# RWKV attention and a mixture of experts: x by channel, row statistics on two engines, weight halves from the raw weights

## The diff under test

- The host hands over x also transposed (by channel), and the mixes, decay and first as columns, and b1 as columns. x of a chunk is loaded by channel with its previous time step (257 columns); the transposes of x, of the constants and of b1 on TensorE go away. The halves are formed from SBUF, in one instruction of 4 x 257 columns on each engine after chunk 0.
- The halves of a weight matrix come from the raw weights: ScalarE writes the upper half with a scale for each channel, VectorE the lower half by one scalar_tensor_tensor, in four parts of 256 columns; the scaled copies on VectorE and GpSimd go away.
- The residual is four scalar_tensor_tensor of 256 columns that also give the row sums; ScalarE takes the mean and four Squares with accumulated sums. The last chunk keeps bn_stats. x1 is normalised one step later, after the exponentials.
- The opening steps have another order: chunk 0's x is issued from ScalarE's queue, Wk right after one small transfer, k of chunk 0 starts on the first channel half, and ScalarE in step 0 does the inverse before the next gates.

```diff
+        def load_turned(sp, c):
+            skip = 1 if c.number == 0 else 0
+            for b in range(B):
+                sp.dma_start(xt[c.slot][:, :, b, skip:TC + 1],
+                             xT[b].rearrange("(c p) t -> p c t", p=P)[:, :, c.number * TC - 1 + skip:(c.number + 1) * TC]).then_inc(xt_in[c.slot], 16)
...
-            load_chunk(sp, xin[0], x, plain(0), xin_in[0])
-            for n, row in enumerate([...mix_k, mix_v, mix_r, decay, first...]):
-                sp.dma_start(const_rows[n * CC:(n + 1) * CC, :], row).then_inc(consts_in, 16)
+            sp.dma_start(consts_c[:], columns).then_inc(consts_in, 16)
             load_matrix(0, wkT)
             load_matrix(1, wvT)
             load_matrix(2, wrT)
+            load_turned(sp, plain(1))
...
-            pool.wait_ge(setup_dve, 2)
-            scale_matrix(pool, 1)
...
-            scale_matrix(pool, 2)
...
             def spread_of(c):
+                    pool.wait_ge(squared, c.upto(J))
+                    pool.tensor_scalar(var_e[:], sum_2[:], 1.0 / C, EPS, ALU.mult, ALU.add).then_inc(vare_done, 1)
...
                 if i.exists:
                     split_piece(i)
+                    if late.exists:
+                        spread_of(late)
...
-            idle_products(6, vr_ps[0][:])
+            idle_products(16, vr_ps[0][:])
...
+                    if c.number == 0 and mat == 0 and oc == 0 and n % (len(terms) // CC) == 0:
+                        pe.wait_ge(w_lo, 2 * (cc + 1))
+                        pe.wait_ge(*((first_xl, cc + 1) if cc < CC - 1 else (xl_done, 1)))
...
-                    if (i + 2).exists:
-                        transpose_x(i + 2)
...
             def upper_weights(n):
-                act.wait_ge(scaled[n], 2 * CC)
-                act.activation(wq[:, n, :, 0, :, :], wscaled_of(n), ACT.Copy).then_inc(w_hi, 1)
+                act.wait_ge(weights_in[n], 16)
+                for cc, a, factor in parts():
+                    act.activation(wq[:, n, a, 0, cc, :], raw_matrix(n, cc), ACT.Identity,
+                                   scale=factor[:, n, cc:cc + 1]).then_inc(w_hi, 1)
...
-                for cc in range(CC):
-                    act.activation(xh[c.slot][:, cc, :, 1:TC + 1], xT_ps[:, cc, :].rearrange("p (b t) -> p b t", b=B),
-                                   ACT.Copy).then_inc(xh_done, 1)
+                act.activation(xh[c.slot][:].rearrange("p c b t -> p (c b) t")[:, :, 0:TC + 1],
+                               xt[c.slot][:].rearrange("p c b t -> p (c b) t")[:, :, 0:TC + 1], ACT.Copy).then_inc(xh_done, 1)
...
+            def square_rows(c):
+                act.wait_ge(res_done, c.upto(RES))
+                after(act, rstd_done, (c - 1).upto(1))
+                act.activation(neg_mean[:], sum_1[:], ACT.Copy, scale=-1.0 / C).then_inc(mean_done, 1)
+                act.wait_ge(mean_done, c.upto(1))
+                for j in range(J):
+                    after(act, squared, c.number * J + j)
+                    act.activation(squares[:], xres[c.slot][:, j // TH, j % TH, :], ACT.Square, bias=neg_mean[:, j:j + 1],
+                                   accum_out=sum_2[:, j:j + 1]).then_inc(squared, 1)
...
                 if i.exists:
-                    exponents(i)
                     if i.number == 0:
                         copy_v(i, 1)
+                    exponents(i)
+                if (i - 2).exists:
+                    normalise_x1(i - 2)
...
+                if i.number == 0:
+                    upper_halves(i + 2)
+                    inverse(i)
+                    act.preload_act_table(ACT.Sigmoid)
+                    gates(i + 1)
+                    act.preload_act_table(ACT.Exp)
...
-                if (i - 1).exists:
-                    normalise_x1(i - 1)
+                if (i - 1).exists and i.number < NCH:
+                    square_rows(i - 1)
...
             def lower_weights(n):
-                dve.wait_ge(w_hi, n + 1)
-                dve.tensor_tensor(wq[:, n, :, 1, :, :], wscaled_of(n), wq[:, n, :, 0, :, :].bitcast(F32), ALU.subtract).then_inc(w_lo, 1)
+                for part, (cc, a, factor) in enumerate(parts()):
+                    dve.wait_ge(w_hi, 2 * CC * n + part + 1)
+                    dve.scalar_tensor_tensor(out=wq[:, n, a, 1, cc, :], in0=raw_matrix(n, cc), scalar=factor[:, n, cc:cc + 1],
+                                             in1=wq[:, n, a, 0, cc, :].bitcast(F32), op0=ALU.mult, op1=ALU.subtract).then_inc(w_lo, 1)
...
-                dve.tensor_tensor(xres[c.slot][:, b], wo_bank(c, b), xres[c.slot][:, b], ALU.add).then_inc(res_done, 1)
+                for h in range(TH):
+                    dve.scalar_tensor_tensor(out=xres[c.slot][:, b, h], in0=wo_bank(c, b)[:, h, :], scalar=1.0, in1=xres[c.slot][:, b, h],
+                                             op0=ALU.mult, op1=ALU.add,
+                                             accum_out=sum_1[:, b * TH + h:b * TH + h + 1]).then_inc(res_done, 1)
...
-                              (residual_1, i - 1), (statistics, i - 1), (choose, i - 2), (lower_halves, i + 2)]
+                              (residual_1, i - 1), (choose, i - 2), (lower_halves, i + 2)]
```

More of the change, by code:

```diff
@@ L81, in upto, with build @@
         return self.m * (self.every * each) + (self.off * each + n)
-def build(nc, x, decay, first, mix_k, mix_v, mix_r, wkT, wvT, wrT, woT, w1, b1, w2, b2, wgT, bg, out):
+def build(nc, x, wkT, wvT, wrT, woT, w1, w2, b2, wgT, bg, xT, columns, b1_columns, out):
     B, T, C = x.shape
@@ L188, in build @@
         mv = sb("mv", [P, J, 2])
+        sum_1 = sb("sum_1", [P, J])
+        sum_2 = sb("sum_2", [P, J])
+        squares = sb("squares", [P, C])
         phase_a = ExitStack()
@@ L193, in build @@
         rec = [sb(f"rec{n}", [P, J, REC], F32, phase_a) for n in range(RECS)]
-        xin = [sb(f"xin{n}", [P, B, TH, C], F32, phase_a) for n in range(2)]
+        xt = [sb(f"xt{n}", [P, CC, B, TC + 2], F32, phase_a) for n in range(2)]
         xres = [sb(f"xres{n}", [P, B, TH, C], F32, phase_a) for n in range(2)]
@@ L281, in build @@
         setup_act, setup_dve = sem("setup_act"), sem("setup_dve")
-        scaled = [sem(f"scaled{n}") for n in range(3)]
+        first_xh, first_xl = sem("first_xh"), sem("first_xl")
         w_hi, w_lo = sem("w_hi"), sem("w_lo")
-        xin_in = [sem(f"xin_in{n}") for n in range(2)]
+        xt_in = [sem(f"xt_in{n}") for n in range(2)]
         xres_in = [sem(f"xres_in{n}") for n in range(2)]
-        xT_done, xh_done, xl_done = sem("xT_done"), sem("xh_done"), sem("xl_done")
+        xh_done, xl_done = sem("xh_done"), sem("xl_done")
         k_done, r_done, v_done, v_out, gate_out = sem("k_done"), sem("r_done"), sem("v_done"), sem("v_out"), sem("gate_out")
@@ L317, in build @@
         c_bn, c_mv, c_var, c_rstd, c_res = (sem(n) for n in ("c_bn", "c_mv", "c_var", "c_rstd", "c_res"))
+        RES = B * TH
         REC_DMAS = 2 * J * 16
@@ L405, in wo_bank, with raw_matrix, parts @@
             return k_ps[:, 0, :].rearrange("p (h d) -> p h d", h=TH) if b == 1 and c.number >= NCH - 2 else wo_ps[:]
[L407 to L415, removed]
-                for cc in range(CC):
-                    eng.tensor_scalar(wscaled_of(n)[:, a, cc, :], src[:, cc * C:(cc + 1) * C], factor[:, n, cc:cc + 1], 0.0,
-                                      ALU.mult, ALU.add).then_inc(scaled[n], 1)
+        def raw_matrix(n, cc):
+            return wraw[n][:].rearrange("p c b t -> p (c b t)")[:, cc * C:(cc + 1) * C]
+        def parts():
+            return [(cc, a, (unmix_c, mix_c)[a]) for cc in range(CC) for a in range(2)]
         block = ctx.enter_context(nc.Block())
@@ L472, in step @@
                 if c.exists and (c - 2).exists:
-                    sp.wait_ge(xT_done, (c - 2).upto(CC))
-                    load_chunk(sp, xin[c.slot], x, c, xin_in[c.slot])
+                    sp.wait_ge(xl_done, (c - 2).upto(1))
+                    load_turned(sp, c)
                 if (i - 2).exists:
@@ L583, in spread_of @@
             def spread_of(c):
[L584 to L587, removed]
+                if c.number == NCH - 1:
+                    pool.wait_ge(mv_done, J)
+                    pool.tensor_scalar(neg_mean[:], mv[:, :, 0], -1.0, 0.0, ALU.mult, ALU.add).then_inc(mean_done, 1)
+                    pool.tensor_scalar(var_e[:], mv[:, :, 1], 1.0, EPS, ALU.mult, ALU.add).then_inc(vare_done, 1)
+                    pool.wait_ge(mean_done, c.upto(1))
+                else:
+                    pool.wait_ge(squared, c.upto(J))
+                    pool.tensor_scalar(var_e[:], sum_2[:], 1.0 / C, EPS, ALU.mult, ALU.add).then_inc(vare_done, 1)
+                pool.wait_ge(vare_done, c.upto(2, 1))
                 pool.tensor_tensor(rstd[:, c.slot, :], var_e[:], half_neg[:], ALU.pow).then_inc(vare_done, 1)
-                pool.wait_ge(vare_done, c.upto(3))
+                pool.wait_ge(vare_done, c.upto(2))
```

(138 more changed lines are left out.)

34 lines of the change are left out of this document (13 added, 21 removed).

## The computation

```python
# x: (2, 2048, 256) float32; C = 256; 8 experts of 256 -> 1024 -> 256, the best 2 for each token
xx = pad(x, one row of zeros in front)[:, :-1, :]
xk = x * mix_k + xx * (1 - mix_k)            # the same for v and r
k, v, r = xk @ Wk.T, xv @ Wv.T, xr @ Wr.T
rwkv = sigmoid(r) * wkv(decay, first, k, v)  # a stabilised scan along time
x = layernorm(x + rwkv @ Wo.T)
logits = x @ Wg + bg; top 2, softmax of the two
out = sum over the two of score * (act(x @ W1[e] + b1[e]) @ W2[e] + b2[e])   # gelu or silu
x = layernorm(x + out)
```

## Where the time went without the edit

| | |
|---|---|
| time, median of 3 runs | 688.1 us (687.56 to 694.36) |
| the profiled execution | 694.94 us, span 693.0 us |
| TensorE (PE) busy | 629.8 us, 91% |
| VectorE (DVE) busy | 459.1 us, 66% |
| ScalarE (ACT) busy | 378.3 us, 55% |
| GpSimd (POOL) busy | 334.1 us, 48% |
| mean granted TensorE clock | 0.954 |

### Profiler output for the unedited kernel

The page is one execution under the profiler, slowest core; times in us unless marked ns, Lnnn a source line. Parts: engine busy times, 40 slices in busy tenths (PEclk is TensorE's granted clock), DMA queues, the critical chain, the costliest instruction groups (busy, mean ns, idle before and its releaser), DMA issues.

```text
span 693.0 us, 14687 instructions
## 1 busy us (share of the span) xinstructions
PE 629.8 (91%) x4555; PEld 581.2 (84%) x4555; DVE 459.1 (66%) x1051; ACT 378.3 (55%) x690; POOL 334.1 (48%) x322
## 2 busy tenths in 40 slices
PE   7999999999977778999999999999999999999900
PEld 5787888878864567999999999999999999999900
DVE  4879999999998565555646465566575565555334
ACT  3566685585765223646463636375564646464417
POOL 6112037546546768229257374357384366131335
PEclk9999999999989789999999999999999999999965
DMA  8610221421324645532633525323516322331267
GB/s 245 169 32 0 92 92 63 138 85 54 108 92 152 223 156 150 160 58 38 175 47 124 94 46 154 64 49 119 96 29 177 55 42 42 53 46 17 35 197 309
DMA packets 53309, 70.61 MB, mean 102 GB/s; under 512 B 5482, under 2 KB 46900, under 8 KB 53076
## 3 DMA queue, kind: packets, MB, share of 16 engines
q1 hardware_dynamic: 31012, 43.24, 19.0%
q0 software_dynamic: 13216, 17.09, 14.0%
q10 hardware_dynamic: 8976, 8.82, 4.8%
HBM read 40.86 MB, written 29.06 MB: 101 GB/s over the span
## 4 chain that ended last, share of the span: by engine, by line
PE 71%; DVE 11%; issue 6%; ACT 5%; DMA 3%; POOL 2%; SPq 0%; DVEq 0%; ACTq 0%; POOLq 0%
PE y_ps L884 27%; PE hT_ps L875 26%; PE vr_ps L705 6%; PE k_ps L705 5%; ACT zz L1137 2%; PE xT_ps L893 2%; PE wo_ps L713 2%; DVE o_all L1225 2%; POOL records_dram L611 2%; PE small_ps L727 1%; DMA recs<-records_dram 1%; DVE xl L1301 1%; PE xT_ps L775 1%; PE xT_ps L696 1%; DVE nd L1232 1%
## 5 line engine op out<-in xcount | busy, mean ns | idle before, releaser
L875 PE MATMUL hT_ps<-xTh,wx 128*128 128x256 f32 x1120 | 208.2, 284 | 3.0 <-DVE aTl L1195 2.7
L649 POOL DMA_INDIRECT x_dram<-y_sb,dest x70 | 108.6, 1551 | 195.2 <-DVE y_sb L1212 117.7
L884 PE MATMUL y_ps<-wx,aTh 128*128 128x256 f32 x1088 | 190.9, 279 | 2.3 <-DVE y_sb L1212 2.3
L875 PEld LDWEIGHTS hT_ps<-xTh,wx 128*128 128x128 f32 x1120 | 175.5, 190 | 3.6 <-DVE aTl L1195 3.6
L1195 DVE TENSOR_TENSOR aTl<-hT_ps,aTh 128x512 fp32r<-128x512 f32 x140 | 93.5, 689 | 123.0 <-ACT aTh L1098 120.8
L884 PEld LDWEIGHTS y_ps<-wx,aTh 128*128 128x128 f32 x1088 | 165.4, 189 | 2.7 <-issue 2.7
L875 PE MATMUL hT_ps<-xTl,wx 128*128 128x256 f32 x560 | 157.3, 281 | 0.0
L884 PE MATMUL y_ps<-wx,aTl 128*128 128x256 f32 x544 | 151.7, 279 | 0.0
L1092 ACT ACT_TABLE_LOAD x33 | 42.3, 1283 | 161.4 <-PE hT_ps L875 159.8
L1092 ACT ACTIVATE hT_ps<-hT_ps,b_c 128x256 f32<-128x256 f32 x280 | 113.7, 469 | 23.7 <-PE hT_ps L875 21.1
L611 POOL DMA_INDIRECT records_dram<-rec,slot_i x64 | 77.4, 1209 | 64.7 <-DVE slot_i L1351 34.1
(11 more groups left out here) (198 smaller groups left out, 845.3 us busy)
## 6 DMA issues: line engine op xcount, KB each, us to landing
staging<-in_L_ffn_W SPq DMA_DIRECT2D x16, 1024.0 KB
recs<-records_dram ACTq DMA_DIRECT2D x33, 261.0 KB, 3.4
xin<-in_L_attn_x SPq DMA_DIRECT2D x16, 256.0 KB, 4.3
xres<-in_L_attn_x SPq DMA_DIRECT2D x16, 256.0 KB, 3.2
x_dram<-rec SPq DMA_DIRECT2D x16, 256.0 KB, 3.4
zz<-x_dram SPq DMA_DIRECT2D x8, 512.0 KB, 7.6
out<-zz SPq DMA_DIRECT2D x8, 512.0 KB, 4.4
records_dram<-pad_rec SPq DMA_DIRECT2D x8, 261.0 KB, 3.9
```

The source lines that it names most:

```text
L649: pool.indirect_dma_start(sums, bass.IndirectOffsetOnAxis(ap=dest[t.slot][:, h:h + 1], axis=0), y_sb[t.slot][:, h, :], None, bounds_check= ...
L875: ins = pe.matmul(hT_ps[b][:, f, :], wx[:, s, part, off:off + P], xpart[t.slot % 2][:, cc, :], start=k == 0, stop=k == len(terms) - 1)
L884: ins = pe.matmul(y_ps[h], apart[t.slot % 2][:, fc, h * P:(h + 1) * P], wx[:, s, part, off:off + C], start=k == 0, stop=k == len(terms) - 1)
```

## Forecast, written ahead of the run

It took TensorE and VectorE, both nearly full, to bound attention's steps, with the routing choice as the new limit. 3 + 5 + 2.5 + 2 = 12.5 us, nearly all on the path, took 688.1 to about 676 us, range 670 to 683.

## Measured

Change in run time: -1.4%.

| | before | after |
|---|---|---|
| time, median of 4 runs each | 691.2 us (687.6 to 695.0) | 681.2 us (680.7 to 684.3) |
| ratio of the runs | | 0.9858, 95% interval 0.9824 to 0.9892 |
| the profiled execution | 694.94 us, span 693.0 us | 680.65 us, span 678.9 us |

The change makes the kernel faster by 1.4%, 9.8 us by the ratio (0.0142 x 691.2). Against the 688.1 us of the first three runs of before it is 6.9 us. The two profiled executions lie 14.1 us apart in span: the one of before is at the slow end of its runs, the one of after at the fast end.

What follows compares the result with a forecast made beforehand.

Steps and rivals of the forecast that it cites:

- The opening: Start of the kernel: first projection at about 8 us instead of 11.10, 3 us won.
- The first two steps: First two steps of attention, before the steady ones: 2.5 us won.
- The steady steps: Repeating attention steps from one k projection to the next, 25.4 us before: 5 us won over them.
- 1.1 us a step: Gain claimed for each steady step, with the next k at about 24.3 us instead of 25.4.
- The mechanism at full clock: Steady steps: routing choice, needing scores at about 18 us, becomes the limit; choice, lower half, scans, first difference precede k.
- The last steps: End of attention, where VectorE alone was said to set the pace: 2 us won.
- The residual in pieces: VectorE's residual in four pieces with sums: perhaps 0.5 us more a chunk.
- The prediction's strongest rival: Normalising x1 and squares make TensorE wait 2 to 3 us in six steps: about 690 us; no separate chance.

## Afterwards

### Why the prediction was right, and where its size was off

**What the time came from.** The prediction gave 676 us with a range of 670 to 683, that is 12.1 us less than the 688.1 it started from; measured were 681.2 us, 9.8 us less by the ratio of 0.9858 (0.9824 to 0.9892). The main cause is that the change took work off both engines that set the pace of attention: the transposes of x off TensorE and the row statistics off VectorE. With the statistics alone put back on VectorE the kernel was 3.8 us slower than the changed one by the ratio (0.9913, 0.9888 to 0.9938). With 8 transposes a chunk put back on TensorE and no one waiting for them it was 2.5 us slower (0.9894, 0.9863 to 0.9925). In the traces the last k projection, that of chunk 7, came 2.2 and 3.3 us later. The earlier start is the third part: with the first projection held back by 1.9 us the kernel was 2.2 us slower (0.9890). The three add up to 8.5 us of the 9.8, and each is uncertain by about 2 us; their intervals overlap that of the changed kernel, and it is the starts in the traces that show them apart. What the halves of the weights from the raw matrices and the single instruction for the halves of a chunk gave was not measured by itself.

With the transposes back and ScalarE's upper halves of chunks 3 to 7 waiting for them the kernel was 5.7 us slower (0.9941, 0.9914 to 0.9968). That is not the price of the wait before the change: VectorE waited 3.2 us for the halves there, from 60 to 165 us, and 0.6 us in before's trace, from 60 to 172 us.

**The opening, 3 us forecast.** The first projection was expected at 8 us and came at 8.48, before at 11.10: 2.6 us.

**The first two steps, 2.5 us forecast.** The lead, the time by which TensorE reaches a point sooner than before, grew from 2.6 to 4.7 us by the k projection of chunk 2: 2.1 us.

**The steady steps, 5 us forecast: the term that was mis-sized.** From the k projection of chunk 2 to that of chunk 7 the lead grew by 4.1 us: 1.4 to chunk 3 and 2.7 over the four steps from there, which took 103.30 us before and 100.64 after. At 1.1 us a step these four should have given 4.4. The mechanism at full clock was the one forecast: VectorE waits for the scores, in four steps 4.8 us, and the choice of experts, the lower half, the scans and the first difference set the next k. With the lower half moved ahead of the choice, into that wait, the steps fell to 23.9 us, and the kernel took 679.6 us (ratio 0.9815). But the prediction read "1.1 us a step" from one step of 25.4 us and an expected 24.3, and took all steps alike. They are of two kinds, since in two of the four TensorE's clock fell during a v projection (7.1 to 7.3 us in place of 5.7):

| steps from k of chunk 3 to k of chunk 7, us | at full clock | with the clock fallen |
|---|---|---|
| before | 25.15, 25.54 | 26.29, 26.32 |
| after | 24.70, 24.58 | 25.89, 25.47 |
| after, statistics back on VectorE | 25.03, 25.47 | 25.36, 25.47 |
| after, transposes back on TensorE | 24.92, 24.65 | 26.33, 26.34 |

At full clock the change gave 0.7 us a step, and the statistics alone bring nearly all of it back, the transposes 0.1. With the clock fallen it gave 0.6 us a step; there the transposes bring all of it back and the statistics nothing. Before the change TensorE had no idle time in the second kind (busy 26.29 of 26.29 and 26.32 of 26.32 us), so its own work set them; in the first kind VectorE was busy 24.58 of 25.54 us in the step quoted by the prediction, and giving it its statistics back gives the step its length back.

**The last steps, 2 us forecast.** The lead went from 8.8 us at the last k to 10.2 at the experts' first product, 1.4 us, by a way not foreseen; that it lies near the forecast is luck. The prediction had VectorE alone set the pace here. Before, the chain of waits left VectorE at 203 us and ran over GpSimd's transfers of records (203.66 to 215.03 and 222.10 to 232.65 us). The lead fell to 5.9 us in between, as the chain of the changed kernel shows:

```profile
206.44 0.20 ACT neg_mean L1025
...
206.66 0.61 ACT squares L1029 x2
...
209.25 0.41 POOL var_e L586
...
209.73 2.03 POOL rstd L588
...
211.84 0.41 POOL shift L590
212.28 2.08 ACT rec L1037 x4
...
214.40 1.97 PE xT_ps L762 x8
```

For chunk 6 the new way to x1 over ScalarE and GpSimd is the longer one: from the last k to these transposes it is 50.2 us, and 46.9 us with bn_stats on VectorE for this chunk (before 47.3). Before, though, the statistics of chunk 7 stood on GpSimd behind eight transfers of records:

```profile
231.66 0.98 POOL L611 DMA_INDIRECT records_dram<-rec,slot_i  x1 [0.30 <-issue]
232.65 0.28 POOL L585 TENSOR_TENSOR var_e<-mv,eps_b 128x4 f32<-128x4 f32 x1
```

Now GpSimd takes them up at 225.00 us, 7.6 us sooner, and the lead at the transposes of x1 of chunk 7 is 7.6 us (236.71 against 229.09). The other 2.6 us come behind the scores of chunk 7, and 1.9 of them at one place: the kernel before began its last choice of experts (244.66 us) 2.1 us after the scores had ended, the changed kernel 0.1 us after them (235.19 us). For what VectorE waited there the profile does not say, and there is one trace of before, so whether this belongs to the change stays open. Shortening chunk 6's way alone moved nothing at the experts (238.39 us against 237.92); the clock was at 0.50 from 230 to 240 us in that run.

**What was priced well.** The residual in pieces was put at 0.5 us more a chunk. It was 2 x 0.68 us, now it is 9.0 + 2.0 us for six chunks, 1.83 each: 0.48 more.

**The way to the other side.** The prediction's strongest rival had TensorE wait 2 to 3 us a step for x1, since normalising it now stands behind the exponentials. It happened once, 0.3 us by TensorE's waits, in the step after the k projection of chunk 3, and not in the other steady steps. With the transposes put back and the halves waiting for them it came twice, 0.7 us together.

### What to carry to other kernels

Price a removed piece by what ends last in its stage after it is gone: here 6 us of transposes on TensorE were worth 2.5 us, most of it where TensorE and not VectorE set the step. When two engines are both nearly full, ask for each what the step would be by the other alone. A wait put back into the new kernel is not the wait that the old one had; look at who waits, and how long, in both. When a prediction finds the next limit, look at once for work that can be moved into the wait ahead of it; moving the lower half ahead of the choice on VectorE gave about 3 us more. Take the length of a step from several steps, and keep those in which the clock fell apart.

### What the runs showed of the hardware

- TensorE's granted clock fell in the midst of attention, in stretches where the engine was busy throughout. It fell in two of the four steady steps of each of the two kernels. Ahead of it 16 narrow score products (128x8, 1.9 us) had run, and in the kernel before also the 8 transposes; then the 512-column products of the v projection started 0.43 us apart in place of 0.24, for some 3 us, and that of the changed kernel took 7.28 us in place of 5.7. The same score products ran in the other two steps, and the clock stayed at 1.00 there, so they alone do not decide it. Of the two levels it is 1.2 in place of 2.4 GHz. The Trainium skill, TensorE: Matmul & The Clock Gate, section "Part 1: The HAM clock gate (the "warmup" mystery)", knows the same two levels and ties the lower one to an idle engine; these traces have it also with an engine that had no idle time in the profile (busy 2.00 of 2 us in each stretch from 80 to 86 us of the changed kernel).
- GpSimd's power on 128x4 took 2.03 us instead of 1.04 while VectorE ran operations with two inputs in SBUF (209.73 us of the changed kernel's trace), and the small operations around it 0.4 instead of 0.2 us. Beside VectorE's scans and differences, which read one input from PSUM, it took 1.04 (113.07 us). The Trainium skill, GPSIMD Engine Reference, section "1. Specifications", says that GpSimd shares its SBUF interfaces with VectorE and contends with VectorE instructions that have two SBUF inputs; the trace agrees.
- A sum along the row is a second instruction: 187 ns behind a Square on ScalarE, 82 ns behind the residual on VectorE. Four squares with their sums so took 2.5 us of ScalarE's time (206.66 to 209.16 us), where bn_stats and bn_aggr had taken 1.9 us of VectorE's (189.97 to 191.90 us before).
